# Last attention of a graph layer and a gated attention layer: eight tiles of head 6 beside it instead of sixteen, two probability rows instead of four, and the gate product by blocks of tokens

## The chip, the cores and the metric

The kernel runs on one core of a Trainium2 chip. The metric is the device time of one execution in microseconds (us). Beside it a profiled execution gives, for each engine, what ran when. The engines are PE (TensorE, matrix products and transposes), DVE (VectorE), ACT (ScalarE), POOL (GpSimd, which here mostly issues indirect DMAs) and SP (SyncE, which issues the plain DMAs).

## The reference

Two layers work on 1250 tokens (nodes) of 1024 numbers. The first is a graph convolution over 40,000 edges with a residual. The second is attention with eight heads of 64, in which each token picks, for each head, one of eight value experts and one of eight output experts. Cut to what matters:

```python
x = x + relu(aggregate(layernorm(x) @ W) + b)        # 40,000 edges and the loops
u = layernorm(x)
gates = sigmoid(u @ w_gate)                          # per token, head and expert
sel = argmax(gates); gm = one_hot(sel) * gates
values = einsum('bhne,ehdk,bnd->bhnk', gm, value_experts, u)
attn = softmax(causal(q * SCALE @ k))
out = attn @ values
out = einsum('bhne,ehkd,bhnk->bhnd', gm, output_experts, out).sum(heads)
x = x + out
```

All of it is float32. The kernel splits each operand of a product into a high and a low part, so most products are two or three passes of PE.

## The kernel before, in words

Tokens lie in ten tiles of 128 (1280 with padding). All synchronisation is written by hand with semaphores. Each engine works through its own list in the order in which the code writes it, and a wait holds back whatever stands behind it on that engine.

**The gate stage.** The last step of the graph layer makes ten tiles one after another. PE makes the product of a tile (L1409), DVE scales it and adds the residual, and DVE and ACT normalise it into `h`. Then `transposes` (L1226 on) turns a tile with eight transposes into two PSUM banks, `xT_hi_part` on ACT copies it out and `xT_lo_part` on DVE subtracts the copy from the bank. `xT_bank` says which pair of banks a tile uses: of this stage there are four pairs. When all ten tiles stand in SBUF and the gate weights (stage "G", one chunk in ring slot 0) are split by `split_hi` and `split_lo`, PE makes the gate product (L1436 to L1440): for each of eight slices of the inner dimension three column pieces of 512, 512 and 256 tokens, three products each, 72 in all.

**Heads.** For head h, the attention result goes out token by token to DRAM in the order of its experts (`scatter_rows`, ten indirect DMAs on POOL), comes back in that order in one load on SP (`load_sorted`), and is multiplied with the output expert of each tile of 128 sorted rows (`y_tile`, four products of PE into two banks). There are CAP = 17 such tiles for a head, called (head, j) below; the last ones are mostly padding. ACT copies the left half of a tile out and DVE the right half (`y_part`), and POOL adds the tile to the output in DRAM with an indirect accumulating DMA (`scatter_y`, L926). Tiles of heads 5, 6 and 7 rotate through seven buffers in SBUF (`y_last`), counted from 0 anew in each head. Before a head's first tile POOL waits until all tiles of the head before have landed:

```python
                if j == 0:
                    sums_sent(pool, h - 1)
```

**The last attention**, that of head 7, has no values work to stand beside. The tiles of heads 5 and 6 do. The attention goes over ten rows i of 128 queries. For each, PE makes the scores (`sim_row`), DVE their maximum (`row_max`), ACT the exponentials (`exps`), DVE the scaling (`row_norm`); the scores have one set of banks, so row i + 1 of them waits for the exponentials of row i. Rows 2q and 2q + 1 make pair q. Its step j (`attend_step`) turns probability blocks (L1291), ACT and DVE split them (`pT_hi_part`, `pT_lo_part`), and two steps later they are multiplied with the values. Masked columns are dropped: row i has (i + 1) x 128 columns.

Tables set the order. `units` says which tiles are made in row i, `DUE` which steps of which pair, `groups_after` after which row a group of four sorted tiles is turned (`s_group`), `chunks_at_last` which output weights are split. In the kernel before, `prob_of` spreads the rows over four probability buffers. All 17 tiles of head 5 stand in rows 1 to 5 and sixteen tiles of head 6 in rows 6 to 10 (BESIDE = 16). Tiles beside the attention share one pair of banks, 0 and 1 (`is_beside`, `y_bank`); the others alternate between two pairs.

After score row 9 PE turns the first eight tiles of the result of head 7 into rows (`turn_rows_part`, "part 0"), ACT copies them, and POOL sends them. After pair 4, in row 10, come the last two ("part 1"). On POOL part 0 stands ahead of tile (6, BESIDE - 4) and part 1 ahead of tile (6, BESIDE). Then the load of head 7 and its 17 tiles follow.

Of the kernel before, what the change touches and what calls it, by code (L numbers as in the profile page):

```python
# [32 lines left out]
P = 128  # L33
# [55 lines left out]
LAST_SLOTS = 12  # L89
# [5 lines left out]
BESIDE = CAP - 1  # L95
# [17 lines left out]
def slots_of(stage, h):  # L113

    if stage == "G":
        return [0]
# [79 lines left out]
def build(nc, x, src, dst, gnn_w, gnn_b, w_q, w_k, w_gate, value_experts, output_experts, out):  # L196
    with ExitStack() as ctx:
# [145 lines left out]
        far_lo = at("far_lo", 4 * HALF * RING, [P, FAR_SLOTS, HALF], F32R)  # L343
        r = Region(4 * HALF * (RING + LAST_SLOTS))
# [4 lines left out]
        y_far = at("y_far", 4 * HALF * LAST_SLOTS, [P, D], F32)  # L349
        prob_last = [r.put("prob_2", [P, 7 * P], F32), r.put("prob_3", [P, 8 * P], F32)]  # L350
# [242 lines left out]
        def xT_bank(n):  # L593


            return 2 * (n % 2) if n < TILES else 2 * (n % 4)
# [57 lines left out]
        def prob_of(g, i, of):  # L654

            if g == HEADS - 1 and i % 4 >= 2:
                return prob_last[i % 4 - 2][:, of]
            return prob[:, i % 2, of]

# [10 lines left out]
        counts = {1: (3, 0), 2: (3, 0), 3: (4, 0), 4: (4, 0), 5: (3, 0), 6: (0, 3), 7: (0, 4), 8: (0, 3), 9: (0, 2), 10: (0, 4)}  # L670
        units, begun = {}, [0, 0]
        for i, pair in counts.items():
            units[i] = []
            for n in range(2):
                units[i] += [(first + n, begun[n] + j) for j in range(pair[n])]
                begun[n] += pair[n]
        assert begun == [CAP, BESIDE]
        groups_after = {1: (first, 1), 2: (first, 2), 3: (first, 3), 4: (first, 4), 5: (second, 0), 6: (second, 1),
                        7: (second, 2), 9: (second, 3), 10: (second, 4)}
        chunks_at_last = {1: ("O", second, 4, 6), 2: ("O", second, 6, 8), 4: ("O", second + 1, 0, 1),  # L680
                          5: ("O", second + 1, 1, 2), 6: ("O", second + 1, 2, 3), 7: ("O", second + 1, 3, 4)}
        DUE = {2: [(0, 0), (0, 1)], 3: [(0, 2)], 4: [(1, 0), (1, 1)], 5: [(1, 2), (1, 3)], 6: [(2, 0), (2, 1), (2, 2)],
               7: [(2, 3), (2, 4)], 8: [(3, 0), (3, 1), (3, 2)], 9: [(3, 3), (3, 4), (3, 5)], 10: [(4, k) for k in range(7)]}
# [122 lines left out]
        def _(pool):  # L806
# [147 lines left out]
        def _(act):  # L954
# [109 lines left out]
            for t in range(TILES):  # L1064
                xT_hi_part(t, TILES + t)
            split_hi(act, "G", 0)
            split_hi(act, "QK", 0)
# [11 lines left out]
            def exps(g, i, w):  # L1079
# [7 lines left out]
                act.activation(prob_of(g, i, slice(0, w)), bank[:, 2:5, :].rearrange("p b c -> p (b c)")[:, 0:w], ACT.Exp,  # L1087
# [35 lines left out]
            def last_attention(g):  # L1123

                for i in range(TILES + 1):
                    mine = units.get(i, [])
# [3 lines left out]
                    for k in range(max(len(steps), len(mine))):  # L1130
                        if k < len(steps):
                            q, j = steps[k]
                            if j <= q:
# [1081 lines left out]
```

## Time and profile before

| What | Value |
|---|---|
| Median of 3 runs (lowest, highest) | 1447.86 us (1441.85, 1449.98) |
| The profiled execution's own time | 1449.77 us |
| Its span | 1448.0 us |
| PE busy | 1269.1 us (88%) |
| DVE busy | 976.7 us (67%) |
| ACT busy | 623.2 us (43%) |
| POOL busy | 440.7 us (30%) |
| Mean granted PE clock, of full speed | 0.954 |
| 1320 to 1360 us: PE busy, clock | 27.87 of 40 us, 0.74 |
| 1400 to 1448 us: PE busy, clock | 24.36 of 48 us, 0.75 |

Times inside the span count from its start. A product's line in the timeline gives its start, how long it ran, and in brackets how long its engine sat idle before it and for whom. The clock of PE is granted in two levels, 1.2 and 2.4 GHz; a granted clock of 0.5 is the lower, 1.0 the upper.

### The profile page before, as it was taken

The page shows a single profiled execution, that of the slowest core. Times are in us where ns is not written, and L with a number is a line of the kernel's source. Part 1 is how long each engine was busy: PE and PEld are TensorE (multiplying, and loading weights), DVE is VectorE, ACT ScalarE, POOL GpSimd, SP SyncE. Part 2 cuts the span into 40 slices and gives each one's busy share as a digit, 9 for nine tenths or more (in the row PEclk, how much of TensorE's full clock was granted, in tenths as well). Part 3 has the DMA queues.
Part 4 walks back from the last instruction along what each step waited for, and adds up shares of the span by engine and source line. Part 5 has one row for each costly group of instructions (what it writes and reads, how often), then busy time and mean ns, then how long its engine had stood idle before and what let it go on. Part 6 is the DMA issues. An engine that isn't in the chain of part 4 may idle for free.

```text
span 1448.0 us, 24023 instructions
## 1 busy us (share of the span) xinstructions
PE 1269.1 (88%) x8139; PEld 1091.3 (75%) x8140; DVE 976.7 (67%) x1929; ACT 623.2 (43%) x1171; POOL 440.7 (30%) x527
## 2 busy tenths in 40 slices
PE   5678798898899999999999999999999999957754
PEld 4456575687699998997998898899799889935533
DVE  7667886877456654876776677587677667665543
ACT  5658776411411223434443444443444344354432
POOL 4345565000000001107304502610730450064456
PEclk9889999999999999999999999999999999977868
DMA  7000200232613002319416713831841661156638
GB/s 243 1 1 2 59 1 3 101 117 81 194 73 116 22 1 49 111 23 163 118 37 116 153 49 65 146 107 23 159 123 36 115 155 47 44 110 134 113 88 140
DMA packets 127279, 124.43 MB, mean 86 GB/s; under 512 B 99479, under 2 KB 99479, under 8 KB 125111
## 3 DMA queue, kind: packets, MB, share of 16 engines
q1 hardware_dynamic: 105015, 76.56, 18.2%
q0 software_dynamic: 22144, 46.32, 18.1%
q8 instruction: 70, 1.15, 0.3%
q14 instruction: 50, 0.41, 0.1%
HBM read 62.43 MB, written 90.69 MB: 106 GB/s over the span
## 4 chain that ended last, share of the span: by engine, by line
PE 57%; DVE 13%; issue 5%; ACT 3%; DMA 3%; POOL 1%; POOLq 0%; DVEq 0%; ACTq 0%; SPq 0%
PE bank L706 11%; PE bank L707 11%; PE bank L708 11%; PE bank L1409 5%; PE bank L1569 4%; PE bank L1570 4%; DVE rowstat L2050 2%; PE bank L1282 2%; DVE picked L2023 2%; PE bank L1506 2%; PE bank L1507 2%; PE bank L1284 1%; DVE pT_lo L2075 1%; PE bank L1291 1%; PE bank L1540 1%
## 5 line engine op out<-in xcount | busy, mean ns | idle before, releaser
L706 PE MATMUL bank<-ring_hi,xT_hi 128*128 128x256 f32 (+1 forms) x1440 | 452.2, 314 | 6.0 <-DVE y_own L2141 4.0
L708 PE MATMUL bank<-ring_hi,xT_lo 128*128 128x256 f32 (+1 forms) x1440 | 427.0, 297 | 0.0
L707 PE MATMUL bank<-ring_lo,xT_hi 128*128 128x256 f32 (+1 forms) x1440 | 426.8, 296 | 0.0
L706 PEld LDWEIGHTS bank<-ring_hi,xT_hi 128*128 128x128 f32 x1440 | 276.9, 192 | 17.3 <-issue 8.0
L708 PEld LDWEIGHTS bank<-ring_hi,xT_lo 128*128 128x128 f32 x1440 | 276.1, 192 | 7.2
L707 PEld LDWEIGHTS bank<-ring_lo,xT_hi 128*128 128x128 f32 x1440 | 277.2, 192 | 3.3
L1096 ACT ACTIVATE pT_hi<-bank 128x512 fp32r<-128x512 f32 x120 | 71.7, 598 | 172.5 <-PE bank L1291 172.5
L926 POOL DMA_INDIRECT out_dram<-y_prob,tok x30 | 46.8, 1559 | 312.1 <-ACT y_prob L1187 303.2
L1087 ACT ACTIVATE prob<-bank,rowstat 128x128 f32<-128x128 f32 (+4 forms) x80 | 67.8, 847 | 148.9 <-DVE rowstat L2054 148.2
L926 POOL DMA_INDIRECT out_dram<-y_own,tok x72 | 113.5, 1576 | 58.3 <-ACT y_own L1187 23.1
L2050 DVE TENSOR_REDUCE rowstat<-bank 128x1 f32<-128x128 f32 (+4 forms) x80 | 71.0, 888 | 69.1 <-PE bank L1510 68.8
L2075 DVE TENSOR_TENSOR pT_lo<-bank,pT_hi 128x512 fp32r<-128x512 f32 x120 | 80.5, 686 | 43.0 <-ACT pT_hi L1096 42.5
L1779 DVE TENSOR_SCALAR onehot<-iota,now,key_offset 128x320 bf16<-128x320 f16 x320 | 98.4, 371 | 8.1 <-issue 4.7
L894 POOL COPY o_rows<-ids 128x10 int32<-128x10 int32 (+2 forms) x9 | 2.4, 263 | 299.4 <-ACT o_rows L1167 299.4
L901 POOL DMA_INDIRECT o_dram<-o_rows,row_at x80 | 81.7, 1022 | 24.7 <-issue 21.0
L858 POOL TENSOR_SCALAR dyn<-iota,pool_src 128x128 bf16<-128x128 f16 x92 | 60.4, 666 | 91.1 <-PE bank L1350 89.2
L1328 PE MATMUL bank<-onehot 128*128 128x320 bf16 x320 | 63.7, 310 | 27.9 <-DVE onehot L1779 12.0
L2141 DVE COPY y_own<-bank 128x512 f32<-128x512 f32 x72 | 49.6, 690 | 53.7 <-PE bank L1570 47.8
L590 DVE TENSOR_TENSOR ring_lo<-raw,ring_hi 128x512 fp32r<-128x512 f32 x89 | 58.7, 688 | 38.5 <-ACT ring_hi L575 38.5
L575 ACT ACTIVATE ring_hi<-raw 128x512 fp32r<-128x512 f32 x97 | 57.4, 625 | 57.4 <-DMA raw<-L_ffn_value_experts_dram 54.2
L706 PE MATMUL bank<-xT_hi,ring_hi 128*128 128x512 f32 (+3 forms) x216 | 78.4, 363 | 4.0 <-DVE ring_lo L590 4.0
L1282 PE MATMUL bank<-pT_hi,vv 128*128 128x256 f32 x240 | 65.0, 292 | 18.6 <-DVE pT_lo L2075 18.0
(250 smaller groups left out, 2706.2 us busy)
## 6 DMA issues: line engine op xcount, KB each, us to landing
raw<-L_ffn_value_experts_dram SPq DMA_DIRECT2D x128, 128.0 KB, 2.9
raw<-_ffn_output_experts_dram SPq DMA_DIRECT2D x128, 128.0 KB, 2.8
o_dram<-o_sorted SPq DMA_DIRECT2D x8, 1096.5 KB, 7.2
o_sorted<-o_dram SPq DMA_DIRECT2D x7, 1096.5 KB, 5.5
h<-in_x_dram SPq DMA_DIRECT2D x9, 512.0 KB, 5.8
xres<-in_x_dram SPq DMA_DIRECT2D x9, 512.0 KB, 3.3
out_dram<-xres SPq DMA_DIRECT2D x9, 512.0 KB, 2.6
raw<-in_L_gnn_W_dram SPq DMA_DIRECT2D x16, 256.0 KB, 4.7
```

The costliest lines, as they stand in the source:

```text
L706: return [pe.matmul(acc_ap, w_hi, m_hi_ap, start=start, stop=False), pe.matmul(acc_ap, w_hi, m_lo_ap, start=False, stop=False), pe.matmul( ...
L707: pe.matmul(acc_ap, w_hi, m_lo_ap, start=False, stop=False),
L708: pe.matmul(acc_ap, w_lo, m_hi_ap, start=False, stop=stop)]
L901: pool.indirect_dma_start(o_dram[h][:, :], bass.IndirectOffsetOnAxis(ap=row_at[:, t, h:h + 1], axis=0), rows_of(h)[:, t, :], None).then_in ...
L926: pool.indirect_dma_start(out[:, :], bass.IndirectOffsetOnAxis(ap=tok[:, h % 2, j:j + 1], axis=0), y_tile_of(h, j)[:, :], None, bounds_che ...
L1087: act.activation(prob_of(g, i, slice(0, w)), bank[:, 2:5, :].rearrange("p b c -> p (b c)")[:, 0:w], ACT.Exp, bias=rowstat[:, 0, i % 2:i % ...
L1096: act.activation(pT_hi[:, n % 2, :], bank[:, 5 + n % 2, :], ACT.Copy).then_inc(pT_hi_done, 1)
L1282: pe.matmul(o[:, of], vv[:, u, :], pT_hi[:, nj % 2, where], start=u == 0, stop=False, skip_group_check=u == 2 * q + 1)
L1409: last = pe.matmul(bank[:, 2 * (t % 2) + n, :], a[:, t % 2, u, :], of[:, u, cols(n, HALF)], start=(begin and u == 0), stop=(end and u == T ...
L1779: return dve.tensor_scalar(to, iota[:, :], of, key_offset[:, b:b + 1], ALU.subtract, ALU.is_equal)
L2050: dve.tensor_reduce(rowstat[:, 2, i % 2:i % 2 + 1], bank[:, 2:5, :].rearrange("p b c -> p (b c)")[:, 0:w], AX_X, ALU.max).then_inc(max_don ...
L2075: dve.tensor_tensor(pT_lo[:, n % 2, :], bank[:, 5 + n % 2, :], pT_hi[:, n % 2, :], ALU.subtract).then_inc(pT_lo_done, 1)
```

## The change

It has two parts.

1. **The last attention and the tail.** `prob_of`, the two extra probability buffers and the table `DUE` are gone: rows alternate between two buffers, and pair q is attended whole in row 2q + 2, one step after each tile (`due`). ACT makes the exponentials of an even row after the last split of that row's pair, since they overwrite a buffer of it. Head 5's tiles are spread over rows 1 to 6, three in a row and two in row 6. Only tiles 0 to 7 of head 6 stand beside the attention, two in each of rows 7 to 10 (BESIDE = 8). The group turned after row 5 moves to row 6. Tiles 8 to 16 of head 6 follow the attention in `output`, with two pairs of banks, and the weight chunks 4 to 7 of head 7 are split between them. On POOL, part 0 now stands ahead of tile (6, 6) and part 1 ahead of tile (6, 8).
2. **The gate.** Its weights go to ring slot 11 and are split, with those of queries and keys, at the start of the graph product. PE turns tiles 0 to 3, multiplies their 512 tokens (24 products), then turns 4 to 7 and multiplies, then 8 and 9. The tiles use two pairs of banks. On ACT and DVE the parts of tiles 0 to 3 come ahead of the normalisation of tile 9.

The diff, cut to its core:

```diff
-LAST_SLOTS = 12
+LAST_SLOTS = RING
...
-BESIDE = CAP - 1
+BESIDE = 8
...
     if stage == "G":
-        return [0]
+        return [11]
...
-            return 2 * (n % 2) if n < TILES else 2 * (n % 4)
+            return 2 * (n % 2)
...
-        counts = {1: (3, 0), 2: (3, 0), 3: (4, 0), 4: (4, 0), 5: (3, 0), 6: (0, 3), 7: (0, 4), 8: (0, 3), 9: (0, 2), 10: (0, 4)}
...
+        units = {1: [(first, j) for j in range(0, 3)], 2: [(first, j) for j in range(3, 6)],
+                 3: [(first, j) for j in range(6, 9)], 4: [(first, j) for j in range(9, 12)],
+                 5: [(first, j) for j in range(12, 15)], 6: [(first, j) for j in range(15, CAP)],
+                 **{7 + i: [(second, 2 * i), (second, 2 * i + 1)] for i in range(4)}}
+        groups_after = {1: (first, 1), 2: (first, 2), 3: (first, 3), 4: (first, 4), 6: (second, 0), 7: (second, 1)}
```

On POOL:

```diff
-                if j == BESIDE - 4:
+                if j == BESIDE - 2:
                     scatter_rows(HEADS - 1, 0)
                 if j == BESIDE:
                     scatter_rows(HEADS - 1, 1)
```

On ACT in the graph layer (DVE likewise, with `split_lo` and `xT_lo_part`):

```diff
             a_hi_part(1)
+            split_hi(act, "G", 0)
+            split_hi(act, "QK", 0)
             for t in range(TILES):
+                if t == TILES - 1:
+                    for u in range(4):
+                        xT_hi_part(u, TILES + u)
```

On ACT in `exps`:

```diff
-                m = i // 2 if g < HEADS - 1 else max(i // 2 - 1, 0)
-                wait(act, pT_pe, 15 * g + m * (m + 1) // 2)
+                wait(act, pT_pe, 15 * g + (i // 2) * (i // 2 + 1) // 2)
```

On ACT in `last_attention` (DVE likewise, where `row_norm` follows the last step's part):

```diff
-                    steps = DUE.get(i, [])
-                    if i < TILES:
+                    steps = ready[1] + 1 if ready else 0
+                    if not steps and i < TILES:
                         exps(g, i, (i + 1) * P)
...
+                        if k < steps:
+                            pT_hi_part(*ready, k)
                         if k < len(mine):
                             y_part(*mine[k])
+                        if k == steps - 1 and i < TILES:
+                            exps(g, i, (i + 1) * P)
```

On PE at the gate:

```diff
-            for k in range(KT):
-                for c, w in ((0, HALF), (HALF, HALF), (2 * HALF, NP - 2 * HALF)):
+            for c, w in ((0, HALF), (HALF, HALF), (2 * HALF, NP - 2 * HALF)):
+                for t in range(c // P, (c + w) // P):
+                    if t < 2:
+                        pe.wait_ge(agg_read, TILES - 1 + t)
+                    transposes(TILES + t, h[:, t, :])
+                pe.wait_ge(xT_lo_done, TILES + (c + w) // P)
+                for k in range(KT):
```

On PE behind the last attention:

```diff
-            y_tile(HEADS - 2, BESIDE, at_of[HEADS - 2, BESIDE // JOBS][BESIDE % JOBS])
+            pe.wait_ge(exp_done, 10 * HEADS)
+            second_at = places(HEADS - 2, BESIDE // JOBS)
+            s_group(HEADS - 2, BESIDE // JOBS)
+            output(HEADS - 2, second_at, begin=BESIDE)
             third_at = places(HEADS - 1, 0)
             s_group(HEADS - 1, 0)
             output(HEADS - 1, third_at)
```

**Place A: ACT in row 4 of the last attention.** The rows are ACT's instructions: `prob` is an exponential row (640 columns is row 4), `pT_hi` the split of a step, a `y_` name the left half of a tile. Before:

```order
L1180 ACTIVATE last_s_hi<-bank 128x512
L1087 ACTIVATE prob,rowstat<-bank,rowstat 128x640
L1096 ACTIVATE pT_hi<-bank 128x512
L1187 ACTIVATE y_picked<-bank 128x512
L1096 ACTIVATE pT_hi<-bank 128x512
L1187 ACTIVATE y_ring_hi<-bank 128x512
L1187 ACTIVATE y_ring_lo<-bank 128x512
L1187 ACTIVATE y_far<-bank 128x512
```

Now:

```order
L1169 ACTIVATE last_s_hi<-bank 128x512
L1084 ACTIVATE pT_hi<-bank 128x512
L1176 ACTIVATE y_own_123<-bank 128x512
L1084 ACTIVATE pT_hi<-bank 128x512
L1176 ACTIVATE y_picked<-bank 128x512
L1075 ACTIVATE prob,rowstat<-bank,rowstat 128x640
L1176 ACTIVATE y_ring_hi<-bank 128x512
```

The exponential row has moved from ahead of the splits and tiles to behind the second of each, and one tile is gone from the row. Rows 2, 6 and 8 change in the same way, with one, three and four splits; odd rows keep the exponentials first.

**Place B: PE behind the last attention.** `fold,oT` turns part 1, `o_sorted` is a group of head 6, `sorted_last` one of head 7, `far_hi` and `far_lo` are a tile's products. Before:

```order
L1523 MATMUL bank<-fold,oT 128x64 x2
L1569 ISA
L1569 MATMUL bank<-far_hi,last_s_hi 128x512
L1570 MATMUL bank<-far_hi,last_s_lo 128x512
L1569 REGISTER_ALU
L1569 MATMUL bank<-far_lo,last_s_hi 128x512
L1570 MATMUL bank<-far_lo,last_s_lo 128x512
L1529 TENSOR_LOAD words
L1529 ISA x2
L1540 MATMUL bank<-ident,sorted_last 128x128 x4
```

Now:

```order
L1511 MATMUL bank<-fold,oT 128x64 x2
L1517 TENSOR_LOAD words
L1517 ISA x2
L1528 MATMUL bank<-ident,o_sorted 128x128 x4
L1557 ISA
L1557 MATMUL bank<-far_hi,last_s_hi 128x512
L1558 MATMUL bank<-far_hi,last_s_lo 128x512
L1557 REGISTER_ALU
L1557 MATMUL bank<-far_lo,last_s_hi 128x512
L1558 MATMUL bank<-far_lo,last_s_lo 128x512
L1528 MATMUL bank<-ident,o_sorted 128x128 x4
```

Where one tile stood between part 1 and head 7's first group, nine tiles and three groups of head 6 now stand.

**Place C: PE at the start of the gate product.** `ident,h` are the transposes of one tile. Before, ten tiles are turned, and then the product takes its three pieces in turn:

```order
L1236 MATMUL bank<-ident,h 128x128 x80
L706 MATMUL bank<-xT_hi,ring_hi 64x512
L707 MATMUL bank<-xT_lo,ring_hi 64x512
L708 MATMUL bank<-xT_hi,ring_lo 64x512
L706 MATMUL bank<-xT_hi,ring_hi 64x512
L707 MATMUL bank<-xT_lo,ring_hi 64x512
L708 MATMUL bank<-xT_hi,ring_lo 64x512
L706 MATMUL bank<-xT_hi,ring_hi 64x256
```

Now four tiles are turned; behind them stand 24 products of 512 columns, of which the last three and what follows are:

```order
L692 MATMUL bank<-xT_hi,ring_hi 64x512
L693 MATMUL bank<-xT_lo,ring_hi 64x512
L694 MATMUL bank<-xT_hi,ring_lo 64x512
L1225 MATMUL bank<-ident,h 128x128 x32
L692 MATMUL bank<-xT_hi,ring_hi 64x512
```

The transposes of a block stand behind the products of the block before.

## Rows read from the trace of the kernel before

**Rows 1.** Timeline of PE in the last attention: start, length, work, idle before.

```profile
1279.41 0.42 PE L1506 MATMUL bank<-kh_st,q_st 128*128 128x384 f32 x1
...
1315.15 0.47 PE L1506 MATMUL bank<-kh_st,q_st 128*128 128x512 f32 x1
...
1326.45 1.12 PE L1540 MATMUL bank<-ident,o_sorted 128*128 128x128 f32 x4 [2.29 <-DMA o_sorted<-o_dram]
1327.22 0.78 PE L1506 MATMUL bank<-kh_st,q_st 128*128 128x512 f32 x1
...
1353.66 0.50 PE L1506 MATMUL bank<-kh_st,q_st 128*128 128x512 f32 x1 [1.41 <-DVE last_s_lo L2134]
...
1371.37 2.38 PE L1523 MATMUL bank<-fold,oT 128*128 128x64 f32 x16
```

**Rows 2.** Timeline of PE: tiles of the output in the last attention.

```profile
1298.06 0.79 PE L1569 MATMUL bank<-ring_hi,last_s_hi 128*128 x1 [4.99 <-ACT y_far L1187]
...
1300.20 0.79 PE L1569 MATMUL bank<-ring_hi,last_s_hi 128*128 x1
...
1309.08 0.49 PE L1569 MATMUL bank<-ring_hi,last_s_hi 128*128 x1 [1.96 <-ACT y_picked L1187]
```

**Rows 3.** Timeline of PE: tiles of head 7.

```profile
1410.93 0.49 PE L1569 MATMUL bank<-far_hi,last_s_hi 128*128 x1
...
1411.95 0.45 PE L1569 MATMUL bank<-far_hi,last_s_hi 128*128 x1
```

**Rows 4.** The page's groups of a step's two splits: count, busy us, mean ns, idle before.

```profile
L1096 ACT ACTIVATE pT_hi<-bank 128x512 fp32r<-128x512 f32 x120 | 71.7, 598 | 172.5 <-PE bank L1291 172.5
...
L2075 DVE TENSOR_TENSOR pT_lo<-bank,pT_hi 128x512 fp32r<-128x512 f32 x120 | 80.5, 686 | 43.0 <-ACT pT_hi L1096 42.5
```

**Rows 5.** Timeline of POOL from part 0 to the last tile.

```profile
1375.35 1.01 POOL L901 DMA_INDIRECT o_dram<-o_rows,row_at  x1 [0.28 <-POOL o_rows L894]
...
1385.52 1.60 POOL L926 DMA_INDIRECT out_dram<-y_ring_lo,tok  x1 [0.30 <-issue]
...
1393.54 1.14 POOL L901 DMA_INDIRECT o_dram<-o_rows,row_at  x1 [0.28 <-POOL o_rows L894]
...
1396.28 1.60 POOL L926 DMA_INDIRECT out_dram<-y_own,tok  x1 [0.30 <-issue]
...
1408.96 1.57 POOL L926 DMA_INDIRECT out_dram<-y_own,tok  x1 [6.18 <-DVE y_own L2141]
...
1439.22 1.54 POOL L926 DMA_INDIRECT out_dram<-y_own,tok  x1 [0.30 <-issue]
```

**Rows 6.** Chain that ended last: the load of head 7.

```profile
1397.30 5.21 DMA sorted_last<-o_dram
```

**Rows 7.** DMA issues from 1270 us: count, us from issue to landing.

```profile
o_sorted<-o_dram SPq DMA_DIRECT2D x1, 1096.5 KB, 10.9
...
out_dram<-y_ring_lo,tok POOLq DMA_INDIRECT x6, 8.8
```

**Rows 8.** Window: PE, PEld, DVE, ACT, POOL busy us, clock, DMA share, GB/s.

```profile
1402.00:1403.00 1.00, 0.44 (x2) 0.44 (x3) 0.00 (x0) 0.00 (x0) 0.21 (x1) 0.50 0.01 0
```

**Rows 9.** Timeline of PE at the gate: transposes, first product, what follows the last.

```profile
352.64 3.66 PE L1236 MATMUL bank<-ident,h 128*128 128x128 f32 x32
...
372.80 0.66 PE L706 MATMUL bank<-xT_hi,ring_hi 128*64 128x512 f32 x1 [3.95 <-DVE ring_lo L590]
...
388.00 0.19 PE L1625 MATMUL bank<-ones 128*1 128x1 f32 x2
```

**Rows 10.** Timeline of DVE: tile 9 read, and the last step of its normalisation.

```profile
352.92 1.28 DVE L1927 SCALAR_TENSOR_TENSOR y<-bank,dinv,bias 128x1024 f32<-128x1024 f32 x1 [1.54 <-PE bank L1409]
...
359.44 0.81 DVE L1743 TENSOR_SCALAR h<-xres,mv,rstd 128x1024 f32<-128x1024 f32 x1
```

**Rows 11.** Groups by line at the gate: count, busy us, mean ns, idle before.

```profile
L1771 DVE TENSOR_TENSOR xT_lo<-bank,xT_hi 128x1024 fp32r<-128x1024 f32 x10 | 11.5, 1217 | 0.4 <-ACT xT_hi L963 0.4
...
L963 ACT ACTIVATE xT_hi<-bank 128x1024 fp32r<-128x1024 f32 x10 | 9.6, 1027 | 2.1 <-PE bank L1236 2.1
```

More of the change, by code:

```diff
@@ L669, in build @@
         first, second = HEADS - 3, HEADS - 2
-        counts = {1: (3, 0), 2: (3, 0), 3: (4, 0), 4: (4, 0), 5: (3, 0), 6: (0, 3), 7: (0, 4), 8: (0, 3), 9: (0, 2), 10: (0, 4)}
[L671 to L683, printed above, removed]
+        units = {1: [(first, j) for j in range(0, 3)], 2: [(first, j) for j in range(3, 6)],
[3 more added lines that the diff above has]
+        groups_after = {1: (first, 1), 2: (first, 2), 3: (first, 3), 4: (first, 4), 6: (second, 0), 7: (second, 1)}
+        chunks_at_last = {1: ("O", second, 4, 6), 2: ("O", second, 6, 8),
+                          **{4 + i: ("O", second + 1, i, i + 1) for i in range(4)}}
         def chunks_in_attention(g):
@@ L1187, in y_part, with output @@
                 act.activation(y_tile_of(g, j)[:, 0:HALF], bank[:, y_bank(g, j), :], ACT.Copy).then_inc(y_act, 1)
-            def output(h, beside={}):
-                for j in range(CAP):
+            def output(h, beside={}, begin=0):
+                for j in range(begin, CAP):
                     y_part(h, j)
@@ L1218, in _ @@
             rows_part(HEADS - 1, 1, 8, TILES)
-            y_part(HEADS - 2, BESIDE)
-            split_hi(act, "O", HEADS - 1, 4)
+            s_hi_part(HEADS - 2, BESIDE // JOBS)
+            output(HEADS - 2, {BESIDE + i: ("O", HEADS - 1, 4 + i, 5 + i) for i in range(4)}, BESIDE)
             s_hi_part(HEADS - 1, 0)
@@ L1422, in _ @@
             pe.wait_ge(xT_lo_done, TILES)
-            for t in range(TILES):
-                if t == 2:
-                    pe.wait_ge(agg_read, TILES)
-                transposes(TILES + t, h[:, t, :])
-            pe.wait_ge(xT_lo_done, 2 * TILES)
             pe.wait_ge(chunk_lo, chunk_number("G", 0, 0) + 1)
@@ L1570, in y_tile, with output @@
                     pe.matmul(bank[:, b + i, :], low[:, G % 2, j % JOBS, :], of, start=False, stop=True).then_inc(y_pe[i], 1)
-            def output(g, first, before={}, after={}):
+            def output(g, first, before={}, after={}, begin=0):
                 now_at = first
-                for j in range(CAP):
+                for j in range(begin, CAP):
                     if j in before:
@@ L1665, in _ @@
                 mine = units.get(i, [])
[L1666 to L1669 removed]
+                for k in range(QUADS + 2):
+                    attend_step(due(HEADS - 1, i), k)
                     if k < len(mine):
@@ L1930, in _ @@
                 dve.wait_ge(agg_read, t + 1)
+                if t == TILES - 1:
+                    for u in range(4):
+                        xT_lo_part(u, TILES + u)
                 dve.wait_ge(xres_in[t % 2], 16 * (t // 2 + 1))
@@ L1938, in _ @@
                     a_lo_part(t + 2)
-            for t in range(TILES):
+            for t in range(4, TILES):
                 xT_lo_part(t, TILES + t)
@@ L2141, in y_part, with output @@
                 dve.tensor_copy(y_tile_of(g, j)[:, HALF:D], bank[:, y_bank(g, j) + 1, :]).then_inc(y_dve, 1)
-            def output(h, beside={}):
-                for j in range(CAP):
+            def output(h, beside={}, begin=0):
+                for j in range(begin, CAP):
                     y_part(h, j)
@@ L2188, in _ @@
             last_attention(HEADS - 1)
-            y_part(HEADS - 2, BESIDE)
-            split_lo(dve, "O", HEADS - 1, 4)
+            s_lo_part(HEADS - 2, BESIDE // JOBS)
+            output(HEADS - 2, {BESIDE + i: ("O", HEADS - 1, 4 + i, 5 + i) for i in range(4)}, BESIDE)
             s_lo_part(HEADS - 1, 0)
```

70 lines of the change are left out of this document (28 added, 42 removed).

## The prediction, made before the changed kernel had run

> **What bounds the kernel now.** The whole-kernel shares say PE (88%), but both edits touch stretches in which PE waits: 27.87 busy us of 40 in the window from 1320, 24.36 of 48 in the last one. So I read the timeline engine by engine there. Two things are to be seen.
>
> First, the last attention. From the scores of row 2 at 1279.41 to the turning of part 0 at 1371.37 [rows 1] go 91.96 us, in which PE is held up once in nearly every row: a tile of the output uses the one pair of banks, ACT's copy of the tile before stands behind the exponentials, and these stand behind the row maximum. The waits are 4.99 us in row 3 and 1.96 us in row 4 [rows 2]. Behind a long wait the clock is at 1.2 GHz: tiles start 2.14 us apart [rows 2], against 1.02 us where PE has been kept busy [rows 3].
>
> Second, POOL. From part 0 at 1375.35 its queue sets the end: eight row sends until 1385.52, four tiles, two row sends until 1396.28 and tile (6, 16); then nothing until (7, 0) at 1408.96, because the rows of head 7 must land, come back (5.21 us [rows 6]), be turned and multiplied; then 17 tiles until the last starts at 1439.22 [rows 5]. The 16 intervals last 30.26 us, 1.89 each. So the time hangs on when part 0 starts and on how long POOL goes from there to (7, 0): 33.61 us now. From (7, 0) to the end nothing changes.
>
> **Part 0 starts earlier.** Up to it stand 17 + 6 tiles where 17 + 12 stood.
> - Six tiles fewer: one in rows 3, 4, 6, 8 each, two in row 7. Rows 3 and 7 run at the lower clock, so three at 2.14; the other three I put at 1.6, between 1.02 and 2.14, since their rows have both clocks. 6.4 + 4.8 = 11.2 us (bounds 6.1 and 12.8, all at one clock).
> - Exponentials behind the tile's copy (place A). In rows 2, 4 and 6 the first tile no longer waits for them: 1.96 in row 4 [rows 2], a little less each as DVE's copy still stands behind the maximum, so 3 x 1.7 = 5.0 (bounds 0 and 5.9).
> - The other side of it: in row 8 all four steps come ahead of the exponentials, and the next scores wait for these. A step costs ACT 0.598 and DVE 0.686 us [rows 4], and two run at once, so the four take about 2 x (0.60 + 0.69 + PE's 0.5) = 3.6 after the scores, of which the maximum, which is needed anyway, hides 1.5 or more; its exponentials used to start right there. I take 1.5 lost (bounds 0 and 5).
> - The group of head 6 behind row 5 stood 2.29 us for the load [rows 1], which took 10.9 [rows 7], and the scores after it ran at the lower clock (0.78 against 0.47 [rows 1]). Now the group is behind row 6, and the load, started by head 5's last group at the end of row 4, has two rows for it. Row 5 lasts 12.07 now (1315.15 to 1327.22); I take 3.3 off (bounds 2.3 and 3.3). What could be late next is the buffer of a tile: seven of them, landing within 8.8 [rows 7], at a tile each 2.5 us or slower, are free.
> - Row 9 loses a group (1.12 in its slow form [rows 1]) and three steps' products: 1.7 (bounds 1.1 and 1.7).
>
> Together 11.2 + 5.0 - 1.5 + 3.3 + 1.7 = 19.7 us (bounds 4.5 and 23.7): part 0 on POOL at 1355.7.
>
> **From part 0 to (7, 0) takes longer.** Eight row sends last 10.17 us, then two tiles instead of four, 3.7; copy and two row sends 3.3 (1393.54 to 1396.28 [rows 5] is 2.74, and 0.5 for the copy): tile (6, 8) at +17.1. It can be ready: part 1 was there for POOL at 1393.54 at the latest, 18.2 after part 0 [rows 5], with four tiles in row 10, and there are two now; at the lower clock that is 4.3 less, and the group and tile behind it cost about what they save. Then (6, 8) to (6, 16), eight intervals of 1.87, to +32.1. Now the wait in front of head 7, which cost nothing before, ends last: POOL must see (6, 16) landed before it starts (7, 0). In a dense stream a tile lands 8.8 us after its start [rows 7]; I take 8.5, as (6, 16) is mostly padding: (7, 0) at +40.6. The bounds of the landing are 5.7, since the tile begun at 1396.28 was down before the window at 1402, whose DMA share is 0.01 [rows 8], and 10.9, a load among tiles [rows 7]. So this stretch is 40.6 against 33.6, 7.0 us longer (bounds 4.2 and 9.4). Under it lie: the load of head 7 (5.21 alone, 10.9 at worst, from +19.4), its first group and tile (1402.5 to 1408.96, 6.4, from +32), the four chunk splits on ACT and DVE.
>
> The Trainium skill, "DMA: Bandwidth & Descriptors", section "Anatomy of one DMA", puts a POOL DMA at about 2.0 us plus its bytes at 436 GB/s; for a tile of 0.5 MB that makes an estimate of 3.2 us, and the stretch would be 1.7 longer, the sum 5.3 lower. The trace disagrees: 8.8 in the stream.
>
> **The gate.** Before: PE ends the graph product and starts turning at 352.64; the product starts at 372.80 and ends at 388.00 [rows 9], 15.2 for 72 products, of which I put 1.4 down to the lower clock at its start (its first product ran 0.66), so 5.5, 5.5 and 2.8 for the three pieces. Ten DVE parts of 1.217 [rows 11] between 360.2 and 372 set its start. Now each tile of a block goes PE 1.05 (a quarter of 3.66, and the last one's own end), ACT 1.03, DVE 1.22 [rows 9, 11], and two pairs of banks let two tiles be under way: 3.45 per two with the signals. The read of tile 9 ends at 354.2 [rows 10]; four tiles are split at 360.9; product 5.5 (DVE normalises tile 9 beneath it, 5.0 from its residual to 360.25 [rows 10]); four tiles 2 x 3.45 + 1.2 = 8.1; product 5.5; two tiles 4.6; product 2.8: 387.4. Each block's transposes stand behind the product before (place C), so little overlaps, and four tiles turned ahead of tile 9's normalisation is what it gains. With PE waiting in between, some of it at the lower clock (1.4 a time at worst, three times): 1 us later than 388.0 in all (bounds -0.6 and +4). The early splits cost nothing: two engines wait for PE at tile 0 of the graph product, DVE 1.54 a tile [rows 10]; if that cover were gone, 2.1 us. The product still waits at the first value split on ACT, 0.6, beside four query steps.
>
> **The sum.** The profiled execution took 1449.77: 1449.77 + 1.0 - 19.7 + 7.0 = 1438.1. It lies 1.9 above the median of the runs, so 1436 as a median. About 0.5% (7 us) is what a measurement of this kernel tells from no change.
>
> **Rivals.**
> - *The rows give less.* If the six tiles leave at the upper clock (6.1) and the exponentials' wait only changes its engine (0 to 2), part 0 comes 9 to 12 earlier, and the stretch behind eats 7: net 1 to 6 us, 1442 to 1447. For it speaks that DVE's order in even rows is unchanged. Against it: rows 3, 5 and 7 don't hang on it.
> - *Slower: the steps hold the scores.* In rows 4, 6 and 8, nine steps stand ahead of the exponentials, with tiles between them on PE, ACT and DVE. Each us that a step takes beyond the 0.9 that I count costs 9 us by row 8. From 2.2 per step on (1.3 x 9 = 11.7) the gain is gone, and at 3 (19 lost) the kernel is 7 slower: about 1455. For it: a step between two slow tiles does have 2.14 between its turns [rows 2]. Against it: only two tiles stand among nine steps in rows 6 and 8 each, and the maximum runs beneath.
> - *The landing is short.* If no queue stands in front of (6, 16), it lands in 5.7 as above or less: the stretch is 4.2 longer or under, 1433 or below. For it: (6, 16) is nearly empty. Against it: head 7's load of 1.1 MB goes among these tiles. By the Trainium skill's estimate of 3.2 us above it would be 1431.
> - *The change does nothing:* if POOL had been bound by its own count of tiles, 20 + 51 sends being the same. Against it stand 11 us of idle POOL before (7, 0) [rows 5].
>
> **How the numbers follow.** Forecast, 1432 to 1440: 0.50. Rows give less (1441 to 1449): 0.22, nearly all within 0.5%. Steps hold the scores: 0.11, slower. Short landing, 1426 to 1432: 0.15. Nothing: 0.02. Faster is the first and fourth and a little of the second, 0.67; same 0.23; slower 0.10. The range 1426 to 1449 leaves out the slow case and the ends of the others.
>
> **What would show it.** In the trace after: POOL idle just ahead of (7, 0) for 5 to 9 us, released by a DMA; part 0 about 20 us earlier; no wait of PE for a load in row 5; in even rows a tile's copy ahead of the exponentials and no wait of 2 us; the gate's product in three bursts ending within 388 to 390. I am wrong if rows 6 and 8 are longer than before, or if PE, not POOL's landing, is what (7, 0) waits for.

## The result, and the profile after

The change makes the kernel a little faster: 1444.61 us median of 20 runs against 1448.95 of 20 of the kernel before on the same chip, ratio 0.9966 (0.9952 to 0.9979), so 4.9 us (3.0 to 7.0). A second timing of the same code gave 0.9956 (0.9938 to 0.9973), 6.4 us. The forecast was 1436, 12 us under the median of the runs that it had. The sign and the range held; the gain is 4.9 or 6.4 us where 12 was forecast.

The first profiled execution took 1441.35 us, with a span of 1439.6, 8.4 below the profile before. It is the lowest of its 20 runs, so its total is no measure of the change, and the stages must be read one by one.

The timeline of PE after, in the last attention (start, length, work, idle before); it answers to [rows 1, 2]:

```profile
1278.13 0.42 PE L1494 MATMUL bank<-kh_st,q_st 128*128 128x384 f32 x1
...
1295.95 0.75 PE L1557 MATMUL bank<-ring_hi,last_s_hi 128*128 x1 [5.12 <-ACT y_far L1176]
...
1306.72 0.48 PE L1494 MATMUL bank<-kh_st,q_st 128*128 128x512 f32 x1
...
1315.93 0.63 PE L1494 MATMUL bank<-kh_st,q_st 128*128 128x512 f32 x1
...
1331.68 0.79 PE L1557 MATMUL bank<-far_hi,last_s_hi 128*128 x1 [3.44 <-ACT y_own L1176]
...
1336.02 0.79 PE L1494 MATMUL bank<-kh_st,q_st 128*128 128x512 f32 x1 [1.41 <-DVE last_s_lo L2126]
...
1353.74 3.67 PE L1511 MATMUL bank<-fold,oT 128*128 128x64 f32 x16
```

Row 2 starts at 1278.13 and the turning of part 0 at 1353.74, so the rows took 75.6 us where [rows 1] have 92.0. The wait for the load in row 5 is gone (1306.72 to 1315.93 has no DMA in it). The wait of row 4 [rows 2] is gone too, but the one of 5.12 in row 3 stays, with its like in rows 5, 7 and 9 (3.77, 3.44 and 3.19). In row 2, an even row, a wait of 2.83 for a weight split on DVE is left. The turning itself took 3.67 us, not 2.38: behind the wait of 3.19 PE was at the lower clock.

The timeline of POOL after, from part 0, to be held against [rows 5]:

```profile
1359.01 1.01 POOL L887 DMA_INDIRECT o_dram<-o_rows,row_at  x1 [0.28 <-POOL o_rows L880]
...
1376.44 1.60 POOL L912 DMA_INDIRECT out_dram<-y_own,tok  x1 [0.98 <-DVE y_own L2133]
1380.27 1.70 POOL L912 DMA_INDIRECT out_dram<-y_own,tok  x1 [2.23 <-ACT y_picked L1176]
...
1393.76 1.55 POOL L912 DMA_INDIRECT out_dram<-y_own,tok  x1 [0.30 <-issue]
...
1400.54 1.57 POOL L912 DMA_INDIRECT out_dram<-y_own,tok  x1 [5.01 <-ACT y_own L1176]
...
1430.25 1.55 POOL L912 DMA_INDIRECT out_dram<-y_own,tok  x1 [0.30 <-issue]
```

Part 0 comes 16.3 us earlier, 1.3 of it from ahead of row 2. Tile (6, 8) stands 17.4 behind it, (6, 16) 34.8, and (7, 0) 41.5, against 33.6 before. POOL stands idle for 5.01 us in front of (7, 0), at the low end of the forecast (5 to 9); the profile names ACT's copy of (7, 0) as the releaser, not a DMA. Behind (7, 0) nothing changed: 39.0 us to the end before, 39.1 now.

What it stood there for, in windows of 1 us (busy us of PE, PEld, DVE, ACT and POOL; PE clock, DMA share, GB/s):

```profile
1393.00:1394.00 1.00, 1.00 (x4) 0.53 (x4) 0.00 (x0) 0.00 (x0) 0.69 (x2) 1.00 1.07 201
1394.00:1395.00 1.00, 0.06 (x1) 0.00 (x0) 0.00 (x0) 0.00 (x0) 1.00 (x2) 1.00 0.90 165
...
1398.00:1399.00 1.00, 0.00 (x0) 0.00 (x0) 0.02 (x1) 0.03 (x1) 0.00 (x0) 0.71 0.10 13
```

The DMA engines are full until (6, 16) has been sent, and take until 1399 to run dry. The chain that ended last goes through the copy of (7, 0), which waited for its buffer, that of (6, 14):

```profile
1390.05 8.84 DMA out_dram<-y_own,tok
1398.98 0.70 DVE y_own L2133
```

The landing of (6, 16) itself, read as the one DMA issued in a window around its start (us from issue to landing), was this before and this now:

```profile
out_dram<-y_own,tok POOLq DMA_INDIRECT x1, 6.4
```

```profile
out_dram<-y_own,tok POOLq DMA_INDIRECT x1, 5.5
```

So (6, 16) was down at about 1399.3 and the copy of (7, 0) done at 1399.7; POOL began (7, 0) at 1400.54. Two waits end within half a us of each other.

### The profile page after: what moved, and what is told of

It reads as the page before. It is cut to its first block, busy times and chain, and to the rows that moved or that the text cites. A ratio compares the mean times of both kernels' runs of the same rounds, so it can differ in the third digit from the quotient of the medians.

```text
span 1439.6 us, 24031 instructions
## 1 busy us (share of the span) xinstructions
PE 1268.0 (88%) x8139; PEld 1089.7 (76%) x8140; DVE 978.3 (68%) x1929; ACT 624.6 (43%) x1171; POOL 441.2 (31%) x527
## 4 chain that ended last, share of the span: by engine, by line
PE 59%; DVE 14%; issue 5%; ACT 3%; DMA 1%; POOL 0%; POOLq 0%; DVEq 0%; ACTq 0%
PE bank L692 12%; PE bank L693 11%; PE bank L694 11%; PE bank L1398 6%; PE bank L1557 4%; PE bank L1558 4%; DVE rowstat L2040 2%; PE bank L1271 2%; DVE picked L2013 2%; PE bank L1494 2%; PE bank L1495 2%; DVE pT_lo L2065 2%; PE bank L1280 1%; PE bank L1273 1%; DMA out_dram<-y_own,tok 1%
```

## The stages of all kernels

Thirteen more profiles came out of the experiments below. These sums are read off the timelines: the rows from the scores of row 2 to part 0 on POOL, the way from there to (7, 0), and the gate from the first transpose behind the graph product to the end of its product.

| Kernel | rows, us | part 0 to (7, 0) | gate | ratio to before (95%) |
|---|---|---|---|---|
| before | 95.94 | 33.61 | 35.4 | 1 |
| gate_only | 96.64 | 33.50 | 35.25 | 0.9995 (0.9970, 1.0019) |
| the change | 80.88 | 41.53 | 36.8 | 0.9966 (0.9952, 0.9979) |
| change_again | 81.13 | 41.87 | 38.1 | 0.9956 (0.9938, 0.9973) |
| tail_only | 81.08 | 42.31 | 36.0 | 0.9977 (0.9953, 1.0001) |
| tiles_16 | 89.69 | 33.85 | 35.25 | 0.9963 (0.9940, 0.9986) |
| four_rows_8 | 82.22 | 42.96 | 36.0 | 0.9974 (0.9950, 0.9998) |
| tiles_12 | 90.41 | 33.48 | 35.25 | 0.9964 (0.9941, 0.9988) |
| rotation | 81.32 | 42.09 | 35.25 | 0.9955 (0.9932, 0.9977) |
| late_splits | 81.06 | 41.33 | 35.25 | 0.9938 (0.9916, 0.9961) |
| gate_pairs | 81.16 | 42.54 | 26.95 | 0.9890 (0.9855, 0.9926) |
| gate_serial | 81.37 | 42.29 | 40.5 | 0.9982 (0.9966, 0.9998) |
| even_rows | 75.82 | 41.79 | 38.2 | 0.9922 (0.9900, 0.9944) |
| gate_and_tail | 80.68 | 41.17 | 26.96 | 0.9878 (0.9851, 0.9904) |
| all_four | 76.74 | 41.38 | 27.1 | 0.9853 (0.9833, 0.9874) |

The intervals reach 2 to 5 us to either side, so the timings set gate_pairs, gate_and_tail and all_four clearly below the change. even_rows lies below the change's first timing, while its interval overlaps that of change_again. The rows column repeats within 0.7 us in the eight kernels that share the change's order and places there (80.68 to 81.37), and it carries the verdicts on the tail. Three expectations below (tail_only, tiles_16, four_rows_8) count the rows only to the turning of part 0 on PE: 92.0 before, 92.6 in gate_only, 75.6 in the change, 75.8 in tail_only, 85.9 in tiles_16 and 77.0 in four_rows_8.

## The experiments

**The two parts of the change alone.** gate_only takes the gate's hunks of the diff (`slots_of`, `xT_bank`, the order at the gate on PE, ACT and DVE), tail_only takes the others.

> The kernel before with only the gate's part of the change (its weights split ahead, its product by blocks of tokens); the last attention is as before. Theory A (the blocks cost 1.5 us and nothing else moves): 36.8 us from the end of the graph product to the end of the gate's, against 35.4 before; every later stretch as before; the time 1.5 us above before, ratio 1.001, between 1.000 and 1.002. Theory B (the early splits or the shorter run of full clock cost more later on, and this is where the tail's gain went): 4 us or more above before, ratio 1.003 or higher.

The gate took 35.25 us, not 36.8, and the time did not move measurably. Neither theory had that gate; the ratio of 0.9995 allows theory A's time and rules out theory B's. The same gate code reads 35.25 in five profiles, 36.8 in one and 38.1 or 38.2 in two; the gate before reads 35.4, 36.0 and 36.0. The means are 36.2 and 35.8: it costs 0.4. In change_again, where it took 38.1, its first two bursts ran from 360.44 to 367.57 and from 375.64 to 382.57, 7.1 and 6.9 us, where the first burst of gate_only took 5.6 (361.69 to 367.26). gate_only also shows a bound on how well a row can be priced from one profile: its last attention has the code of the kernel before, yet the wait for the load in row 5 [rows 1] is not in it (row 5 took 10.3 us, not 12.1), and the rows together were as long (96.6).

> The changed kernel with only the gate's part undone. Theory A (the two profiles add up stage by stage: rows 15.0 shorter, the way from part 0 to tile (7, 0) 7.9 longer, gate 1.5 longer): 7 us faster than before, ratio 0.995, between 0.994 and 0.9965; in its trace part 0 to (7, 0) takes 41 to 42 us and row 2 to the turning of part 0 takes 75 to 77. Theory B (the gate costs nothing in the time, the tail gives only what was measured for the whole change): 4.9 us faster, ratio 0.9966, the same as the changed kernel within 0.5 us.

The rows came as theory A says (75.8 to the turning), and part 0 to (7, 0) took 42.3, 0.3 beyond its band. The timing of 3.3 us (-0.1 to 6.8) is too loose to choose.

**Order against tiles.** tiles_16 is the change with sixteen tiles of head 6 beside the attention; four_rows_8 is the kernel before with eight.

```diff
-BESIDE = 8
+BESIDE = 16
...
+        counts = {1: (3, 0), 2: (3, 0), 3: (4, 0), 4: (4, 0), 5: (3, 0), 6: (0, 3), 7: (0, 4), 8: (0, 3), 9: (0, 2), 10: (0, 4)}
```

> The changed kernel (its gate, its order of steps ahead of the exponentials, two probability rows) with 16 tiles of head 6 beside the attention again, in the rows that had them before. Theory A (steps ahead of the exponentials are worth 2 to 4 us in the rows by themselves, and the tiles and groups the rest of the 15): row 2 to the turning of part 0 takes 87 to 90 us; part 0 to (7, 0) takes 33.6 again; with the gate's 1.5 the time is 0 to 2.5 us below before, ratio 0.998 to 1.000. Theory B (the order is worth nothing or loses, all of the gain is tiles that left): rows 92 us or more, the time 1.5 us or more above before, ratio 1.001 or higher. Theory C (the order gave most of it): rows 82 or less, ratio 0.994.

> The kernel before, with its gate, its four probability rows and its table of steps behind the exponentials, but with eight tiles of head 6 beside the attention as in the changed kernel. Theory A (order worth 2 to 4 us): rows 78 to 80 us, part 0 to (7, 0) 41.5, the time 3 to 5 us below before, ratio 0.9965 to 0.998. Theory B (order worth nothing): rows 75 to 76, the time 7 us below before, ratio 0.995, the same as the changed kernel without its gate. Theory C (order gave most): as before or slower.

The four corners (means where there is more than one profile):

| Order, tiles of head 6 beside | rows | row 2 to (7, 0) |
|---|---|---|
| before's, 16 (before, gate_only) | 96.3 | 129.9 |
| new, 16 (tiles_16) | 89.7 | 123.5 |
| before's, 8 (four_rows_8) | 82.2 | 125.2 |
| new, 8 (the change, four more) | 81.1 | 123.2 |

"Tiles" here means all that goes with eight beside: the eight tiles and three groups of head 6 that leave (two of the tiles and one group from row 10), head 5's tiles over six rows instead of five, and the first two groups of head 6 a row later.

In the rows, the new order alone is worth 6.3 to 7.0 us with sixteen tiles and 1.1 with eight; the tiles are worth 14.1 in the old order and 8.6 in the new. But POOL's way to (7, 0) takes most of what the tiles give: up to (7, 0), the order alone gives 6.3, the tiles alone 4.7, and the tiles behind the order only 0.3. The ratios of tiles_16 and of the change, 0.9963 and 0.9966, agree with that. Theory A had the order right in sign and missed its size both ways. With sixteen tiles the rows took 85.9 to the turning, shorter than its 87 to 90. With eight they took 77.0, between the bands of A and B. The two middle rows of the table are one profile each.

Row by row, from tiles_16 to the change: row 3 is 1.8 us shorter, row 4 2.3, row 5 1.9, row 7 3.8 (two tiles), but row 6 only 0.4, and row 8 is 0.4 longer. Row 4 is even, but has only two steps: the tiles behind its second step stand behind the exponentials (place A). Here is row 8 in tiles_16, on PE's timeline:

```profile
1348.47 0.50 PE L1499 MATMUL bank<-kh_st,q_st 128*128 128x512 f32 x1 [1.41 <-DVE last_s_lo L2130]
1348.81 0.40 PE L1500 MATMUL bank<-kl_st,q_st 128*128 128x512 f32 x1
```

and in the change:

```profile
1336.61 0.63 PE L1495 MATMUL bank<-kl_st,q_st 128*128 128x512 f32 x1
1337.04 0.63 PE L1494 MATMUL bank<-kh_st,q_st 128*128 128x512 f32 x1
```

The same product takes 0.40 there and 0.63 here. Row 7 has two tiles where it had four, with PE waiting 3.44 us for ACT between them, and row 8 then begins at the lower clock. Its second tile starts 5.2 us into the row, where it was 3.3 in tiles_16. These 1.9 us are more than what the tile that left row 8 gave.

**Where the tiles stand.** tiles_12 puts twelve beside (rows 3 and 4 with four, three groups inside).

> The changed kernel with 12 tiles of head 6 beside the attention instead of 8 (two each in rows 8 to 10, three in rows 6 and 7, three groups inside). Theory A (a tile beside costs 1.0 to 1.5 us of rows and spares POOL 1.87 behind part 0, until head 7's own data bind at 33.6): row 2 to part 0 on POOL 84.5 to 87 us (80.9 with 8, 89.7 with 16), part 0 to (7, 0) 34 to 35; the sum 119 to 121.5 against 122.4 (8) and 123.5 (16): 1 to 3 us faster than the changed kernel, ratio to before 0.994 to 0.996. Theory B (tiles cost as much beside as they spare): the sum 122 to 123, no difference from either.

Wrong: the rows took 90.4 us, more than with sixteen, and the sum to (7, 0) 123.9, beyond both theories. I had priced tiles by their number. Rows 3 to 5 have the same tiles as in tiles_16 and took the same (13.2, 9.0 and 11.0 us), so the change's gain there (1.8, 2.3 and 1.9) comes with its spreading of head 5's tiles over six rows and the group that it moves. Rows 6 to 9 with ten tiles of head 6 were only 0.8 us shorter than with twelve, and the turning of part 0 took 1.5 longer at the lower clock. So even_rows keeps the number and moves two:

```diff
-                 5: [(first, j) for j in range(12, 15)], 6: [(first, j) for j in range(15, CAP)],
-                 **{7 + i: [(second, 2 * i), (second, 2 * i + 1)] for i in range(4)}}
+        counts = {1: (3, 0), 2: (3, 0), 3: (3, 0), 4: (3, 0), 5: (2, 0), 6: (3, 0), 7: (0, 1), 8: (0, 3), 9: (0, 2), 10: (0, 2)}
```

> The changed kernel with one tile moved from row 5 to row 6 and one from row 7 to row 8; as many tiles as before in all. Theory A (a tile in an odd row costs 1.8 to 1.9 us, since it stands behind the exponentials on ACT; a third one in row 6 or 8 costs 0 to 0.4, as between 16 and 8 tiles): rows 5 and 7 each 1.8 shorter, rows 6 and 8 at most 0.4 longer, row 2 to part 0 on POOL 77.5 to 79 us instead of 81. Theory B (a tile costs about the same wherever it stands, and what rows 6 and 8 showed was the clock): 80.5 to 81.5, no gain.

Rows 5 and 7 went from 9.4 and 10.8 to 7.1 and 7.5 us, rows 6 and 8 from 9.2 and 10.2 to 9.6 and 10.8 (against change_again). The rows together took 75.8, 5.3 less, more than theory A asked; the third tile in row 8 cost 0.6, a little over its 0.4. Row 7 of the change, on ACT, shows the reason:

```profile
1329.65 1.11 ACT L1075 ACTIVATE prob<-bank,rowstat 128x1024 f32<-128x1024 f32 x1 [2.14 <-DVE rowstat L2044]
...
1330.75 0.59 ACT L1176 ACTIVATE y_own<-bank 128x512 f32<-128x512 f32 x1
1332.93 0.60 ACT L1176 ACTIVATE y_own<-bank 128x512 f32<-128x512 f32 x1 [1.59 <-PE bank L1558]
```

In an odd row the first tile's copy stands behind the exponentials, whatever the number of tiles, and every further tile is added behind that, at the lower clock. In rows 6 and 8 the tiles stand between steps, ahead of the exponentials, and hide under the steps' own waits.

**The way to (7, 0).** rotation lets the seven buffers go on from head to head (`(j + CAP * max(h - HEADS + 3, 0)) % y_cycle(h)` for `j % y_cycle(h)`). late_splits moves the four splits of output weights from tiles 8 to 11 to tiles 12 to 15.

> The changed kernel, with the seven output buffers going round through heads 5, 6 and 7 without starting at the first again in each head, so that tile (7, 0) is copied into the buffer of (6, 10) instead of that of (6, 14). Theory A ((7, 0) waited for its copy, and this for the landing of (6, 14); the last three tiles of head 6 land together): copies of (7, 0) are done before (6, 16) is sent, and (7, 0) starts 0.7 to 1.5 us earlier, 40.0 to 41.0 after part 0, released by a DMA. Theory B (the prediction's: (6, 16) itself takes 8.5 to land): no gain, or up to 1.7 later. Theory C (only the buffer was late, (6, 16) lands in 3 to 4 us as an empty tile): 2.5 us or more earlier. The row at which tile (6, 0) waits for a buffer changes too; up to 1 us in row 7.

The timeline of POOL in rotation; the copies of (7, 0) were done at 1397.1:

```profile
1396.15 1.55 POOL L917 DMA_INDIRECT out_dram<-y_ring_lo,tok  x1 [0.30 <-issue]
1397.14 0.78 POOL L903 COPY tok<-sorted_last 128x17 int32<-128x17 int32 x1
1403.31 1.57 POOL L917 DMA_INDIRECT out_dram<-y_far,tok  x1 [5.39 <-DVE y_picked L2138]
```

POOL still waited, until 7.16 us after it had begun (6, 16). The chain that ended last goes through that tile's landing:

```profile
1396.15 6.04 DMA out_dram<-y_ring_lo,tok
```

It was down at 1402.2, and POOL began (7, 0) 1.1 us later. The wait is for that landing, as the prediction had it. The buffer of (6, 14) is a second wait that ends at the same time, and taking it away alone gains nothing. Theory B holds in kind, with a landing of 6.0, and 7.2 to the start of (7, 0), instead of 8.5.

> The changed kernel, with the last four splits of output weights behind tiles 12 to 15 of head 6 instead of 8 to 11. Theory A (in the changed kernel POOL stands 2.0 us ahead of (6, 9) because a split goes ahead of that tile's copy on ACT and DVE, and 0.2 ahead of the next three because DVE has a tile and a split for each): (6, 8) to (6, 16) takes 15.0 us, not 17.3, and part 0 to (7, 0) 39.2, the time 2.3 us below the changed kernel, ratio 0.995. Theory B (the landing in front of (7, 0) is bound by the data queues, not by when (6, 16) started): (7, 0) at 41.5 after part 0 as before, no gain. Theory C (the splits now stand in front of head 7's first group): part 0 to (7, 0) 43 or more.

(6, 9) came 2.9 behind (6, 8) instead of 3.8, and (6, 16) 16.6 instead of 17.3: 0.8 earlier, where theory A had 2.3, since intervals of 2.0 now stand before the last tiles. Even without a split in front, (6, 9) comes 1.0 later than the 1.87 of a full stream; what holds it is not shown. (7, 0) came 0.2 to 1.2 earlier than in the kernels with the change's tail. The timing (0.9938) overlaps both of the change's.

**The gate.** gate_pairs makes the product in five blocks of two tiles, and turns two more tiles ahead of each:

```diff
-            for c, w in ((0, HALF), (HALF, HALF), (2 * HALF, NP - 2 * HALF)):
-                for t in range(c // P, (c + w) // P):
+            for t in range(TILES + 2):
+                if t < TILES:
...
+                if t < 3 or t % 2 == 0:
+                    continue
+                c, w = (t - 3) * P, 2 * P
```

gate_serial has the same blocks without turning ahead (`(t - 1) * P`, and `range(TILES)`).

> The changed kernel with the gate's product by five blocks of two tiles, each behind the transposes of the next two tiles, so that products run while ACT and DVE split. Theory A (what the changed gate lost is that nothing overlaps): the gate's product ends 27 to 31 us after the graph product, not 36.8, all later stretches the same, the time 6 to 9 us below the changed kernel, ratio to before 0.990 to 0.993. Theory B (ACT and DVE bound it: ten DVE parts of 1.22 and tile 9's normalisation of 5): 32 to 34 us, 3 to 4 faster. Theory C (what comes behind waits for value weights or splits that are no earlier): the gate ends early and the time is the changed kernel's.

> The changed kernel with the gate's product by five blocks of two tiles, but each block's transposes behind the product of the block before, as the change has it with its blocks of four. Theory A (turning ahead of the product is what gate_pairs won, 8.3 us): the gate ends 34 to 39 us after the graph product, against 35.3 (the change) and 26.95 (two tiles turned ahead); the time is the changed kernel's within 3 us. Theory B (smaller blocks are the gain, since the first product starts earlier): 30 us or less.

The gate took 26.95 us with two tiles turned ahead, just under theory A's 27 to 31, and 40.5 without, beyond its 34 to 39. This is what stands between two blocks in gate_serial, on PE's timeline:

```profile
358.74 1.91 PE L1225 MATMUL bank<-ident,h 128*128 128x128 f32 x16
363.28 0.33 PE L692 MATMUL bank<-xT_hi,ring_hi 128*64 128x256 f32 x1 [2.63 <-DVE xT_lo L1761]
```

Each block waits so, four times for 2.63 us and once for 2.37; in gate_pairs the longest wait of PE behind its first product is 1.31. So the overlap is the gain and small blocks by themselves are a loss. It reaches the end of the kernel: the median of gate_pairs, 1435.59, lies 9 us under the change's; that of gate_serial, 1448.43, lies 3.9 above, where theory A had allowed 3.

**The change again, and edits together.**

> The changed kernel once more, unaltered. Theory A (1.5 of gate and 1.6 in head 1 by which the first profile differs from the others' are the clock's chance after a wait of PE, and the tail is fixed by the code): row 2 to (7, 0) 122.4 to 123.7 us again, the gate 35.25 or 36.8, head 1's rows 28.7, 30.2 or 33.3; ratio to before between 0.994 and 0.998. Theory B (the change's own gate is 1.5 longer): 36.8 again.

The tail repeated (123.0 to (7, 0)), and so did head 1's rows (28.7 us). The gate took 38.1, a value that neither theory had.

> The changed kernel with three edits together: the gate by blocks of two tiles turned ahead, the last four splits four tiles later, and the buffers going round through heads 5 to 7. Theory A (they add up): gate 27 us, part 0 to (7, 0) 40.5 to 41.3, 0.5 to 1.5 us below the gate's edit alone: ratio to before 0.986 to 0.990. Theory B (the landing of (6, 16) follows the data engines and the two edits of the tail do nothing): part 0 to (7, 0) 42, ratio 0.989 to 0.991.

> The three edits of gate_and_tail and the two tiles moved from rows 5 and 7 to rows 6 and 8. Theory A (the tiles' place is worth 5 us whatever the rest does, since it is who stands behind the exponentials on ACT): row 2 to part 0 on POOL 75.5 to 76.5 us, part 0 to (7, 0) 41 to 42, gate 27; ratio to before 0.982 to 0.986. Theory B (what even_rows gained was a better clock in that profile): row 2 to part 0 79 to 81, ratio 0.987 to 0.989 as gate_and_tail.

gate_and_tail gave 41.17 and 0.9878, as theory A says. all_four gave rows of 76.7, 0.2 above theory A's band and 2.3 under theory B's, and 0.9853 (0.9833 to 0.9874), 1430.7 us. The gain of place repeats on top of the other edits, so it was not one execution's clock. This version beats both kernels: some 21 us under the one before, 14 under the change.

## Why the prediction was right or wrong

- **What bounds it** (rows until part 0, POOL's way to (7, 0), 39 us behind it): right. The three stages move as named, and nothing changed behind (7, 0). Of the signs listed, one turned against it: row 8 took 10.1 us where the profile before has 8.7, and "rows 6 and 8 longer than before" was to show it wrong. Row 6 got shorter (9.3 from 11.6), and gate_only, with the old row 8, took 10.3 there.
- **Rows, 19.7 forecast: 14.8 to 15.1 went** (bounds 4.5 and 23.7). This is the step that failed, and two terms in it missed in opposite ways. The order (5.0 for the exponentials less 1.5 in row 8) was put at 3.5, and is 6.3 to 7.0 with sixteen tiles. Six tiles, the load and row 9 (11.2 + 3.3 + 1.7 = 16.2) are 8.6 once the order is changed. Each tile had been given a duration at a clock, 2.14 or 1.6 us, wherever it stood. In rows 3, 4 and 7 that was about right (1.8, 2.3 and 1.9 each), in rows 6 and 8 the tile was worth 0.4 and nothing. One of the reasons is the other edit: it put these tiles where they hide, ahead of the exponentials. The load and the group in row 5 gave 1.9, not 3.3, row 9 gave 0.5, not 1.7, and the turning of part 0 gave back 1.5 by the clock, a term that was not in the sum. The 1.5 set against row 8 is not decided: with the same three tiles it took 8.7 and 10.3 us in the old order, 9.7 in the new.
- **Part 0 to (7, 0), 7.0 forecast: 7.9 to 8.9.** Right in kind: POOL waits for the landing of (6, 16). (6, 8) came at 17.4 for 17.1. The eight intervals took 17.3 for 15.0, 2.0 of it ahead of (6, 9), of which late_splits puts 1.0 down to the splits that were listed as lying underneath. From (6, 16) to (7, 0) went 6.8 to 7.6 for 8.5. Here the landing was 5.5 to 6.3, no longer than the 6.4 before, and another 1.2 to 1.3 went until POOL began, a term that was not in the sum. So the rival of the short landing (5.7 or less) had its condition in both profiles of the change (5.5 and 5.7), and still the stretch was 7.9 and 8.3 longer and not 4.2. Two misses nearly cancel, and that 7.0 came out near is luck. By the Trainium skill ("DMA: Bandwidth & Descriptors", "Anatomy of one DMA") the landing of a tile of 0.5 MB would be 3.2 us, an estimate from its fit. The runs do not agree: no (6, 16) landed in under 5.5.
- **The gate, +1.0 forecast: +0.4** as a mean of 35.25 to 38.2, within the bounds, by the mechanism named (no overlap, each burst at either clock).
- **The sum.** By stages of the profiles, (7, 0) comes 6.6 us earlier after row 2 (123.2 for 129.9, means of five and two profiles with the same tail), and the gate takes back 0.4: 6.2, where 11.7 was forecast. The two timings say 4.9 (3.0 to 7.0) and 6.4 (3.9 to 9.0). Not in this sum are head 1's rows, which were shorter with the new gate (last section). Of the rivals, "the rows give less" (1442 to 1447) is what happened, though not by its mechanism: the exponentials' wait did not only change its engine. Its own numbers, 9 to 12 less 7 and less 1.0 for the gate, come to 1 to 4 us and not to the 1 to 6 it states.

The first two profiles' 8.4 us add up as 7.1 of tail, less 1.5 in the gate, 1.6 in head 1's rows and 1.2 ahead of the gate. The 1.2 ahead of the gate and the 1.5 of the gate move from profile to profile of the same code. The 1.6 of head 1 may not be such scatter; the last section has it.

## What to carry to other kernels

Don't price work that leaves a stage by its length alone: ask what stands in front of it on each engine, and carry the price on to where the next engine waits. Two edits to one stage are not summed but tried in a 2x2, since one may take the other's gain, as here (the tiles give 14.1 us of rows alone and 8.6 after the order; up to (7, 0), 4.7 and 0.3). Where an engine waits for another at every block, turn the next block ahead of the product before making blocks smaller.

## What the runs showed of the hardware

**What the clock does behind one and the same wait is not fixed by the wait.** At the start of head 1 PE has a wait of 2.4 us in each of the fifteen profiles. Windows of PE behind it in the change, and then in tail_only, which has the same code at this place and differs in the gate ahead of it (columns as above):

```profile
568.00:571.00 3.00, 3.00 (x29) 3.00 (x28) 0.48 (x3) 0.47 (x1) 0.00 (x0) 1.00 0.00 0
```

```profile
568.00:571.00 3.00, 3.00 (x19) 3.00 (x20) 1.05 (x5) 0.46 (x2) 0.00 (x0) 0.65 0.00 0
...
574.00:577.00 3.00, 3.00 (x16) 3.00 (x16) 0.52 (x1) 2.27 (x3) 0.28 (x2) 0.50 0.00 0
```

In the first the clock stays up and the stretch of five score rows takes 28.7 us; in the second it is at the lower level for some 10 us and they take 33.3; in the kernel before they took 30.2. This is not spread evenly. The three profiles with the old gate read 30.2 (before), 33.3 (tail_only) and 33.3 (four_rows_8); of the twelve with a new gate eleven read 28.7 and gate_pairs 30.2. So the values differ where this code and the gate are the same (before and tail_only; gate_pairs and gate_and_tail), and yet the gate's part of the change may bring some 1.6 to 4.7 us here, by the point in time at which PE arrives or otherwise. The timings do not exclude it: the change's two ratios lie 0.0011 and 0.0021 below that of tail_only, within the intervals. No run tests it. The stretches between head 1's sixth row and head 2 read 91.6 or 93.0 us in the same code, and the gate 35.25, 36.8 or 38.1. Such steps of 1.5 to 4.7 us make profiles of the same code differ; how much of the runs' spread they are was not measured. What decides them stays open; the length of the wait alone does not.

**Tiles added into DRAM land later inside a dense stream, but its last one does not.** In the kernel before, the tiles sent from 1362.9 on that can be read land in 5.6 to 6.9 us. In the change, tiles (6, 9) to (6, 15) land in 7.1 to 8.8 us with the DMA engines full. (6, 16), sent into the same full engines but mostly padding and with nothing behind it, lands in 5.5 us, and in 5.5 to 6.9 over the eleven kernels with eight tiles beside, against 5.9 to 6.4 in the three with sixteen. [Rows 8] had been read as a (6, 16) down within 5.7 us; its own record says 6.4, so it landed just inside that window.
